# A fused attention and feed-forward kernel: Wk and Wq through the sync queue as fp32, key constants and bv at other places

## The edit

Wk and Wq are loaded as fp32 by the sync queue into the regions that hold H and V later, chunk by chunk (Wk o, the first half of Wq o; then the second halves). ScalarE casts Wq, VectorE casts Wk; the Wk casts stand in VectorE's queue behind the set-up values. The loads of X wait for one of the last loads of Wq, those of Wv also for the casts that free their place. In `c_bias` the part that turns the rows into columns becomes `c_columns`, put in six groups later. `centre_bv` stands behind `c_bias` in the first sequence. In the second sequence bv is loaded three groups into the first chunk, and centred behind the second `h_chunk`.

```diff
@@ -246,16 +246,29 @@
         XT3 = [b16v(A_XT + s * 2048, 4096).rearrange("p (c t) -> p c t", t=TT)
                for s in range(4)]
         xsrc = [xt[s].rearrange("(c p) t -> p c t", p=128) for s in range(NSEQ)]
+
         k_wk, k_wq = [None] * EC, [[None] * EC, [None] * EC]
+        q_ld, k_ld = [[None] * EC, [None] * EC], [None] * EC
+
+        def load_q(h, o):
+            dst = f32v(A_V + o * 1024 + h * 512, 512)
+            q_ld[h][o] = sp.dma(slot(), dst, wq[o * 128:(o + 1) * 128, h * 512:(h + 1) * 512])
+            k_wq[h][o] = act.put(lambda e: e.activation(
+                WQ[o][:, h * 512:(h + 1) * 512], dst, AF.Copy, bias=0.0, scale=1.0), q_ld[h][o])
+
+        def load_k(o):
+            dst = f32v(A_H + o * 1024, 1024)
+            k_ld[o] = sp.dma(slot(), dst, wk[o * 128:(o + 1) * 128, :])
+
+        def cast_k(o):
+            src = f32v(A_H + o * 1024, 1024)
+            k_wk[o] = dve.put(lambda e: e.tensor_copy(WK[o], src), k_ld[o])
+
         for o in range(EC):
-            k_wk[o] = pool.dma(slot(), WK[o], wk[o * 128:(o + 1) * 128, :])
-            k_wq[0][o] = pool.dma(slot(), WQ[o][:, 0:512], wq[o * 128:(o + 1) * 128, 0:512])
-        s_q1 = slot()
+            load_k(o)
+            load_q(0, o)
         for o in range(EC):
-            k_wq[1][o] = pool.dma(slot() if o in (0, EC - 1) else s_q1, WQ[o][:, 512:1024],
-                                  wq[o * 128:(o + 1) * 128, 512:1024])
-        for o in range(1, EC - 1):
-            k_wq[1][o] = (s_q1.sem, s_q1.n)
+            load_q(1, o)
         s_x = [slot() for _ in range(4)]
 
         def load_x(seq, ic, s, *after):
@@ -278,11 +291,11 @@
                                        src.rearrange("w r e -> (w r) e"), *lora_free))
             k_lora[:] = ks
 
-        k_x = [load_x(0, ic, ic) for ic in range(3)]
+        k_x = [load_x(0, ic, ic, q_ld[1][5]) for ic in range(3)]
         load_lora(0)
         k_x.append(load_x(0, 3, 3))
         k_wv = [sp.dma(slot(), f32v(A_V + o * 1024, 1024), wv_t[o * 128:(o + 1) * 128, :],
-                       k_x[1]) for o in range(EC)]
+                       k_x[1], k_wq[1][o]) for o in range(EC)]
         k_bv = sp.dma(s_bv, f32v(A_BVC, 1024), bv_h, k_x[1])
 
 
@@ -308,6 +321,8 @@
             AX.X, ALU.add), p1)
         k_bqbk = v_ts1(col(S_T + 24), ps[b][:, 48:49], float(E), ALU.mult)
         bank_give(b, k_bqbk)
+        for o in range(EC):
+            cast_k(o)
         k_fb = v_ts1(sm[:, S_FBC:S_FBC + 48], cf[:, C_FB:C_FB + 48], 1.0, ALU.mult)
         for w in (0, 2, 4):
             k_fb = v_ts1(sm[:, S_FBC + w * 8:S_FBC + w * 8 + 8], cf[:, C_FB + w * 8:C_FB + w * 8 + 8],
@@ -540,7 +555,6 @@
 
 
             b, fr = bank_take()
-            b2, fr2 = bank_take()
             for c in range(EC):
                 for jc in range(4):
                     g = 32 * jc
@@ -554,6 +568,12 @@
                 a = 2 * A_SQ + 512 * i
                 k_mean[i] = sp.dma(s_mean[i], means[seq, :, i], plb[1:98:32, a:a + 512], tok)
                 sq_free[i] = k_mean[i]
+            groups[0] += 2
+            units[0] += 12
+            after_groups(6, lambda: c_columns(tc))
+
+        def c_columns(tc):
+            b2, fr2 = bank_take()
             rows = None
             for jt in range(16):
                 g = 32 * (jt // 4)
@@ -569,8 +589,6 @@
                      ALU.mult, ALU.add, p, k_bqbk)
             bank_give(b2, t)
             k_cj[0] = v_ts1(sm[:, S_CJ:S_CJ + 16], sm[:, S_T + 40:S_T + 56], 1.0 / 32, ALU.mult, t)
-            groups[0] += 2
-            units[0] += 12
 
         def load_mr(seq, ic):
 
@@ -821,20 +839,23 @@
                     h_chunk(seq, jc, sl[jc])
                     if jc == 2:
                         centre_wv()
+                c_bias(seq, sl)
                 k_bvc = centre_bv(k_bv)
-                c_bias(seq, sl)
                 load_r(0, 0)
                 load_r(0, 1)
                 for ic in range(4):
                     v_chunk(seq, ic, sl[ic])
             else:
+
+                kb = []
+                after_groups(3, lambda: kb.append(sp.dma(s_bv, BVC, bv_h, *sq_free)))
                 for ic in range(4):
                     h_chunk(seq, ic, sl[ic])
+                    if ic == 1:
+                        k_bvc = centre_bv(kb[0])
                     if ic > 0:
                         v_chunk(seq, ic - 1, sl[ic - 1])
                     if ic == 0:
-
-                        k_bvc = centre_bv(sp.dma(s_bv, BVC, bv_h, *sq_free))
                         load_r(1, 0)
                     if ic == 2:
                         while pieces:
```

## The computation

```python
# attention, X: (16, 2048, 1024), E = 1024
q = X @ Wq.T + bq;  k = X @ Wk.T + bk;  v = X @ Wv.T + bv
scores = q @ k.T / sqrt(E)                # (i, j)
scores = where(j > i, -inf, scores)
attn = softmax(scores, axis=-2)           # over i, for each key j
x = layernorm(X + attn @ v)
# three blocks, weights of 4 bits with scales for groups of 16, rank-32 LoRA
h = x
for blk in range(3):
    y = gelu(layernorm(qlora(h, 2 * blk)))
    h = qlora(y, 2 * blk + 1) + h
out = layernorm(x + h)
```

## Where the time went without the edit

| | |
|---|---|
| time, median of 3 runs | 1389.23 us (1383.19 to 1437.12) |
| profiled execution: time | 1389.04 us |
| profiled execution: span of the slowest core (core 2) | 1387.5 us |
| spans of the eight cores | 1371.1 to 1387.5 us |
| busy: TensorE matmul / weight load | 1313.5 us (95%) / 610.8 us (44%) |
| busy: VectorE / ScalarE / GpSimd | 698.8 / 750.0 / 356.4 us |
| chain that ended last | PE 76%, DMA 9%, DVE 5%, ACT 4% |
| mean granted TensorE clock of the slowest core | 0.979 |

### Its profile

One profiled execution on the slowest core, in us unless ns is written; L12 is line 12 of the kernel. 1 busy time (PEld: TensorE's weight loads), 2 busy tenths in 40 slices (PEclk: granted clock), 3 DMA queues, 4 the chain that ended last, 5 costly groups with the idle time before them and its releaser, 6 DMA issues.

```text
span 1387.5 us, 21095 instructions; the slowest of 8 cores (1371.1 to 1387.5 us)
## 1 busy us (share of the span) xinstructions
PE 1313.5 (95%) x6740; PEld 610.8 (44%) x6740; DVE 698.8 (50%) x1451; ACT 750.0 (54%) x1107; POOL 356.4 (26%) x284
## 2 busy tenths in 40 slices
PE   6987999898899999999999999999999999999997
PEld 2534444443344444444444444445444444444454
DVE  1234556543344465436562474478534624744785
ACT  0143226663213276525864884676668648846844
POOL 5022333554633235433000057000100000570000
PEclk9998999999999999999999999999999999999999
DMA  9956546897855344693101056015621010550023
GB/s 139 211 183 186 199 131 175 203 239 258 268 185 192 115 169 162 231 337 134 62 1 61 1 174 175 16 62 213 234 101 61 1 61 1 166 166 34 1 92 152
DMA packets 71371, 192.61 MB, mean 139 GB/s; under 512 B 6032, under 2 KB 16864, under 8 KB 68192
## 3 DMA queue, kind: packets, MB, share of 16 engines
q1 hardware_dynamic: 48352, 133.45, 29.9%
q0 software_dynamic: 22912, 57.81, 15.4%
HBM read 158.85 MB, written 46.15 MB: 148 GB/s over the span
## 4 chain that ended last, share of the span: by engine, by line
PE 76%; DMA 9%; DVE 5%; ACT 4%; issue 4%; POOL 2%; DVEq 0%; SPq 0%; ACTq 0%; POOLq 0%
PE ps L217 76%; ACT POOLT L221 4%; DMA POOLT<-qw_t 3%; DMA x1s<-POOLT 3%; DVE POOLT L225 2%; DMA POOLT<-wq 1%; DVE SM L1032 1%; POOL POOLT L105 1%; DMA POOLT<-bv_h 1%; DVE SM L234 1%; DMA POOLT<-lb_h 1%; POOL POOLT L684 1%; DMA POOLT<-sc_t 1%; DVE POOLT L231 0%; DVEq L111 0%
## 5 line engine op out<-in xcount | busy, mean ns | idle before, releaser
L217 PE MATMUL ps<-POOLT 128*128 128x512 bf16 (+2 forms) x5600 | 1239.9, 376 | 29.2 <-ACT POOLT L221 11.9
L217 PEld LDWEIGHTS ps<-POOLT 128*128 128x128 bf16 x5600 | 533.5, 99 | 668.7 <-issue 109.2
L221 ACT ACTIVATE POOLT<-ps,SM 128x512 bf16<-128x512 f32 (+4 forms) x396 | 262.5, 683 | 237.8 <-PE ps L217 155.0
L225 DVE TENSOR_TENSOR POOLT<-POOLT 128x512 bf16<-128x512 bf16 (+1 forms) x448 | 257.0, 609 | 210.9 <-ACT POOLT L221 189.1
L221 ACT ACTIVATE POOLT<-POOLT 128x512 bf16<-128x512 f32 (+4 forms) x234 | 175.1, 761 | 230.4 <-DMA POOLT<-qw_t 113.5
L225 DVE TENSOR_TENSOR POOLT<-ps,POOLT 128x512 bf16<-128x512 f32 (+1 forms) x186 | 124.1, 688 | 154.9 <-PE ps L217 127.5
L990 POOL TENSOR_TENSOR POOLT<-POOLT 128x512 f32<-128x512 f32 x64 | 89.6, 1419 | 377.8 <-DVE POOLT L234 189.9
L411 POOL TENSOR_TENSOR POOLT<-POOLT 128x1024 f32<-128x1024 f32 x48 | 112.8, 2349 | 268.8 <-DMA POOLT<-sc_t 192.1
L221 ACT ACTIVATE POOLT<-POOLT,CF 128x512 bf16<-128x512 bf16 x192 | 154.3, 808 | 30.0 <-DVE POOLT L225 28.8
L221 ACT ACTIVATE POOLT<-POOLT,SM 128x512 bf16<-128x512 f32 (+2 forms) x120 | 109.8, 917 | 80.4 <-DVE SM L228 42.9
L234 DVE SCALAR_TENSOR_TENSOR POOLT<-ps,SM,POOLT 128x512 f32<-128x512 f32 x128 | 96.0, 750 | 85.2 <-PE ps L217 84.8
(11 more groups left out here) (54 smaller groups left out, 242.6 us busy)
## 6 DMA issues: line engine op xcount, KB each, us to landing
POOLT<-qw_t SPq DMA_DIRECT2D x48, 512.0 KB, 4.2
POOLT<-sc_t SPq DMA_DIRECT2D x48, 512.0 KB, 5.3
POOLT<-weffs SPq DMA_DIRECT2D x24, 1024.0 KB, 7.7
POOLT<-xt SPq DMA_DIRECT2D x16, 1024.0 KB, 11.3
x1s<-POOLT POOLq DMA_DIRECT2D x16, 1024.0 KB, 8.1
POOLT<-x1s SPq DMA_DIRECT2D x8, 2048.0 KB, 11.8
POOLT<-x1s SPq DMA_DIRECT2D x64, 256.0 KB, 3.1
out<-POOLT POOLq DMA_DIRECT2D x28, 512.0 KB, 3.6
```

The lines of the kernel that those rows point to most:

```text
L217: return pe.put(lambda e: e.matmul(out, lhsT, rhs, start=start, stop=stop), *after, sig=sig)
L221: return act.put(lambda e: e.activation(out, in_, func, bias=bias, scale=scale, accum_out=acc), *after)
L225: return dve.put(lambda e: e.tensor_tensor(out, a, b, op), *after)
```

## A guess before measuring

The prediction took the kernel to be bound by TensorE, busy 95% of its span. Its terms, 2 + 8.1 + 2.3 + 5.3 = 17.7 us (1.3%), gave 1372 us, range 1362 to 1384.

## Measured

Run time stayed within half a per cent, down by 0.38%.

The changed kernel takes 1381.83 us (median of 12 runs, 1379.61 to 1556.93) beside 1387.75 us of the kernel before. The ratio is 0.9962, 95% interval 0.9948 to 0.9976: 5.3 us, or 0.4%, where 17.7 us were forecast.

A forecast was written before the change was run, and what follows sets the result against it.

The forecast's parts named there:

- the loads: Start of the kernel: Wk and Wq loaded as fp32 by the sync queue and cast on chip gain an estimated 2 us.
- bv: Second sequence: its load, issued earlier and centred a chunk later, costs nothing, removing a 3.58 us wait and 1.7 us of clock: 5.3 us.
- Key constants: Put behind six groups of dense work: first c_bias gains 5.6 + 2.5 us, the second sequence 1.26 us waiting and 1 us clock.
- first step that failed: At the start: fp32 loads run faster than casting loads, so 8.4 MB of Wk and Wq land near 29 us instead of 33.
- second step that failed: ScalarE's sixteen Wq casts precede its evictions, so the product's second half starts near 31 us, where it started at 33.15.
- The prediction's own case for the other side: fp32 loads at about 220 GB/s land near 40 us, casts hold everything 9 us, clock still falls: about 1393 us, within 2%.

## Looking back

### Why the gain was a third of the forecast

The main cause: the change gains about 10 us and gives 5 back in the loads of Wk and Wq. With the key constants and bv moved but the loads left as before, the kernel took 0.9928 of the time before (10.0 us less); with only the loads changed it took 1.0037 (5.1 us more). Together that makes 4.9 us, close to the 5.3 us measured. Two holds make the loss: in ScalarE's queue the casts of Wq stand in front of evictions, so that the product of Wk and Wq ends at 51.7 instead of 46.2 us, and behind the weights the DMA traffic has a hole of 5.5 us, since X waits for them. The forecast was 17.7 us, and two of its terms failed: the loads (2 us gain forecast, 5.1 us loss measured) and bv (5.3 us forecast, 0.7 us measured, not told from nothing). They account for 11.7 of the 12.4 us that are missing.

- **Key constants: right in sum, and in mechanism.** The prediction took 8.1 us for the first sequence and 2.3 for the second, since six groups of dense work would hide the wait for ScalarE and the small matmuls would run at the full clock. Alone they brought 9.3 us of these 10.4 (0.9933, interval 0.9907 to 0.9958). In the changed kernel c_bias with its constants went from 14.1 to 6.5 us in the first sequence (7.6 us, mean over the cores) and the 32 small matmuls from 7.5 us to 4.7 us. How the gain splits between the sequences is not as sure: with the constants alone moved, the profiled execution is 5.6 us ahead of the kernel before when the first constants are done, but only 3.0 us at the second c_bias (443.3 against 446.3 us, means over the cores). Where the rest goes in between was not read.

- **Loads, first step that failed: that fp32 over the sync queue would land 4 us sooner, near 29 us.** The prediction compared about 295 GB/s read by the casting loads with 291 to 337 GB/s of a late stretch of another mix, and took only the last three slices of it: the ten slices of that stretch (52 to 80 us) have 216 to 337 GB/s, 274 in the mean. In the windows of core 4 the casting loads had read 304 GB/s (152 written as bf16, 9 to 31 us), the fp32 loads 298 and 286 GB/s. There was nothing to win; the traffic of the weights thinned out from 33 us on and ended near 34.5 us, and the first matmul of the product came at 11.6 us instead of 9.4 (mean), behind a load, ScalarE's 1.28 us table load and a cast. The Trainium skill, "DMA: Bandwidth & Descriptors", section "Issuing engines are not separate DMA queues", says that DMAs of all issuing engines run on the same 16 DMA engines; the nearly equal rates agree with it. The same page of the Trainium skill says under "Issuing engine by pattern" that the sync and scalar path "is generally faster"; in read rate it was not here, and the measurement decides.

- **Loads, second step that failed: the length of the hold in ScalarE's queue.** The prediction saw that all sixteen casts of Wq stand in front of the evictions, but reckoned 31 us for the start of the second half. It was 35.8: the last seven casts of 0.63 us ran back to back from 31.3 to 35.8 us on the core read, with the eviction that TensorE waited for still to come, and the 5 us of standing still cost clock as well (a granted clock of 0.58 in the 3.6 us behind it), so that the product ended 5.5 us later than before. With the casts behind the evictions it ended 6.4 us earlier, at 45.4 us. The prediction's own case for the other side, a hold of 9 us with fp32 loads at 220 GB/s, had a hold by the casts right and the rate of the loads wrong.

- **Loads, the step that was not there: the traffic behind them.** The prediction followed TensorE and did not ask when the next loads begin. The loads of X wait for one of the last of Wq, and between the two the DMA rate fell to 69 and 27 GB/s for 5.5 us; in the kernel before, where X waited for nothing, the same stretch has 166 and 175, written as bf16 and so read as twice that. What comes later comes later too: the long stretch of traffic ended near 89 us instead of 82. With the casts repaired alone, ScalarE stood some 15 us on the quantized weights there and TensorE then waited 5.2 us near 85 us (mean over the cores; 0.9 in the changed kernel). So that repair gained nothing (0.9966 against 0.9962): the 6.4 us were gone at the first c_bias. With the loads of X also let go earlier, the first c_bias started at 111.8 us instead of 116.2, as in the kernel before. Two holds stood side by side. With both mended the mean span of the cores was 6.8 us below the kernel before, with the casts alone 2.7 us; without the new loads at all it was 7.8 us. So the two holds are nearly the whole loss on the mean core. On the slowest core the gain of the second repair is not told from nothing (ratio 0.9952 against 0.9966, 1.9 us). Whether letting X go earlier without moving the casts would gain anything was not tried.

- **bv, the step that failed: that bv, issued earlier and centred a chunk later, costs nothing.** The prediction had the wait before right: ScalarE sat behind the load of bv. And the earlier load did land in time, 8.8 us after its issue. But there the DMA engines are full (busy 0.96 to 0.98 from 360 to 384 us before, on core 2; 0.99 from 366 to 382 us after, on core 4), and whatever load ScalarE is waiting for then holds it: before it was bv for 10.3 us, after it was the quantized weights for 9.9 us, with the centring of bv, a chunk later, behind them in the same queue and V's additions behind the centring. TensorE's wait grew from 3.1 to 5.0 us in the mean instead of vanishing. With the centring one chunk earlier, in front of that cast, the wait was gone on all eight cores and the kernel took 0.9919 of the time before, 6.0 us below the changed kernel. So the forecast price of such a wait, 5.3 us, was about right (6.0 us, for one that had grown); the claim that the change removes it was not.

### What to carry to other kernels

In a strictly ordered queue, ask of each instruction that waits for a load what stands behind it, and which other load is in flight in the same stretch: to move a load away from a congested stretch helps only if its consumer also leaves the queue position behind the other waiting instruction. When loads are gated on the end of other loads, look for slices near zero in the DMA row: here a hole of 5.5 us at 33 us came out as a later end of the traffic near 85 us, far from where it lay. And where mending one hold gains nothing, compare milestones: if a later point has not moved, a second limit holds it.

### What the runs showed of the hardware

A GpSimd DMA that casts fp32 to bf16 on the way read as fast as a plain fp32 load by the sync queue: 304 against 286 to 298 GB/s on one core with all eight loading. The sync engine also did not get its DMAs out at will: the first fifteen weight loads took it 0.42 to 0.74 us each, the next nine 12.99 us together (core 4). That it was held by the loads already under way is a reading of this; no run tests it. GpSimd issued the first load of X of the changed kernel at 34.4 us, and the DMA engines of that core moved 2 GB/s from 35.0 to 37.9 us, so part of the hole there is the time that these loads took to get going.

The 32 small matmuls (1 row, 1 column) took 7.77 us at a granted clock of 0.50 on the slowest core of the kernel before and 4.7 us behind dense work in the changed one. The clock fell behind them all the same: to 0.54 for 3.2 us before, and to 0.68 for 4.3 us after, on one core each. It fell as well after the standstills that were read: to 0.57 for 4 us after one of 3.6 us before; to 0.58 for 3.6 us after one of 5.1 us, and to 0.50 for 4.6 us after one of 4.6 us, in the changed kernel. By these rows such a wait cost 1.5 to 2.3 us beside its own length.
